# Decoder layer on eight cores: GpSimd makes the scan drives of odd state pairs, TensorE adds all weighed states

## The chip, the cores and the metric

The kernel runs on one Trainium2 chip as one program on its 8 cores. The cores exchange nothing. The metric is the device time of one launch in microseconds, taken at the slowest core; lower is better. The engines of a core are TensorE (PE in the rows, PEld for its weight loads), VectorE (DVE), ScalarE (ACT), GpSimd (POOL) and the queue of SyncE (SP), from which all DMAs of this kernel are issued.

## The reference

One decoder layer on x of shape (4, 512, 128): a Mamba block, causal self attention with 16 heads of 8, cross attention to a context of 154 tokens, and a mixture of 8 experts of width 512. The change lies in the Mamba block, which is, with 256 inner channels and 16 states:

```python
xz = jnp.einsum('bld,de->ble', x, W_in)
xin, z = jnp.split(xz, 2, axis=-1)
xc = _silu(_causal_depthwise_conv(xin.transpose(0, 2, 1), conv_w, conv_b)).transpose(0, 2, 1)
x_dbl = jnp.einsum('bld,de->ble', xc, W_xproj)
dt, Bm, Cm = jnp.split(x_dbl, [DT_RANK, DT_RANK + D_STATE], axis=-1)
dt = jax.nn.softplus(jnp.einsum('blr,rd->bld', dt, W_dt) + b_dt)
A = -jnp.exp(A_log)
def step(h, inp):
    dt_t, B_t, C_t, x_t = inp
    dA = jnp.exp(dt_t[..., None] * A)
    dBx = dt_t[..., None] * B_t[:, None, :] * x_t[..., None]
    h = dA * h + dBx
    return (h, jnp.sum(h * C_t[:, None, :], axis=-1))
_, ys = lax.scan(step, h0, xs)
y = (ys.transpose(1, 0, 2) + xc * Dp) * _silu(z)
return jnp.einsum('bld,de->ble', y, W_out)
```

## The kernel before

Two cores share a batch element. Each takes 512 tokens in two chunks of 256 (`c` = 0, 1) and returns the outputs of the second chunk; for the core with the first half of the tokens the first chunk is padding. Channels lie on the partitions, in `DT` = 2 tiles of 128. The 16 states are taken in 8 pairs (`p` = 0 to 7), so that the Mamba block is a chain of 16 steps, listed in `order`: (0,0) to (0,7), then (1,0) to (1,7). This text numbers them 0 to 15; "pair 6" is (0,6) and "pair 9" is (1,1).

For each pair five things are made:

- ScalarE's `decays` writes exp(dt*A) to `dA` (4 activations of 128x255, line 633), in a ring of 3.
- The drive dt*x*B: GpSimd (`diagonal`, L502) and ScalarE (L649) multiply the identity by columns of B into `diag`; TensorE's `drive` multiplies the turned u = dt*x (`uT`) by it, in 4 fp32 matmuls of 256 columns (L1193) into two PSUM banks. In the second chunk it also adds the last state of the first chunk, `carried` (L1198), which GpSimd makes (L525).
- VectorE's `scan` (L868) runs the recurrence over 128x1024 numbers from `dA` in the state buffer (SBUF) and the drive in PSUM into `hs`.
- TensorE's `spread_c` (L1210) lays C over all partitions in PSUM bank 4, and VectorE's `weigh` (L885) multiplies `hs` by it into `wy` (128x1024, a ring of 3).
- The weighed states are summed into PSUM bank 5. By the table `PE_SUMS` TensorE adds (`sum_states`, L1223, one fp32 matmul of 512 columns for each of the two states of a pair) state 0 of the even pairs and both states of pair 7; GpSimd adds the others into `ysum` (L520, 128x512), which TensorE adds at the chunk's end (L1230). The very last pair's two states are first added by VectorE (L972).

All engines run their instructions in the order written and wait for each other by semaphores. VectorE's order for pair k is scan k+1, weigh k; after weigh 0 stand the second chunk's steps (`steps_dt(1)`, L849, L852, L860), after weigh 9 the gate of the first chunk (`gate_y`), after weigh 11 `residual1(0)` and after weigh 12 `attn_xn(0)` (L830). VectorE splits B and C into three bf16 parts (`bc_parts`, L837 to L844) ahead of scan 0. TensorE's order for pair k is spread_c(k+1), drive(k+3), sum k. GpSimd's is diagonal(k+3), a piece of `late_constants` (constants of the attention stages), then its sums of pair k.

Behind the last sum come `gate_y(1)`, the output projection, attention and the experts, which the change leaves as they are, but for the place of a few instructions. `keep_busy(n, bank)` issues n matmuls on zeros that nobody reads.

## Time and profile before

| | us |
|---|---|
| median of 3 runs | 214.38 (213.52 to 215.12) |
| the profiled execution | 213.58 |
| its span on the slowest core (core 1) | 211.5 |
| spans of the 8 cores | 209.0 to 211.5 |
| TensorE busy | 189.7 |
| VectorE busy | 129.5 |
| ScalarE busy | 113.2 |
| GpSimd busy | 50.8 |

The span goes from the first to the last instruction of a core; 2.1 us of the profiled execution lie around it. Times in the rows below are microseconds from the span's start on core 1, if they are not marked ns. In a row of the timeline "x4" means that four records of the same kind in a row are merged: their first start and the time that they were busy. An fp32 matmul leaves two records. Records of TensorE overlap, so what a group costs is read from the start of one to the start of the next, not from its busy time. A name in brackets is what ended the idle time before the row. The 16 pairs lie between 25 and 92 us.

### The profile page before, as it was taken

The numbers are of one execution on the slowest core, as the hardware profiler recorded it, in microseconds if no ns is written. First come the engines' busy times: TensorE is split into PE (matmuls) and PEld (weight loads), VectorE is DVE, ScalarE is ACT, GpSimd is POOL, SyncE is SP. The second block draws the span as 40 slices with busy tenths as digits, with TensorE's granted clock in tenths as the row PEclk, the third lists the DMA queues.
The fourth block names the chain that finished last, engine by engine and source line by source line (L and its number), as shares of the span: only waits on it lengthen the run. The fifth ranks groups of instructions, "written<-read, shape, count | busy, mean of one in ns | idle before, by whom it ended". The sixth has DMA issues, their size and how long they took to land.

```text
span 211.5 us, 3449 instructions; the slowest of 8 cores (209.0 to 211.5 us)
## 1 busy us (share of the span) xinstructions
PE 189.7 (90%) x1250; PEld 123.9 (59%) x1250; DVE 129.5 (61%) x240; ACT 113.2 (54%) x249; POOL 50.8 (24%) x93
## 2 busy tenths in 40 slices
PE   7899957997699997897998999988899889999994
PEld 2545745655576875445664555534344455799994
DVE  2786798999958999964678974111693235211112
ACT  3579996396636441005785757832435731635350
POOL 6002414999993662700400000000000000000000
PEclk9999996999979999999999999999999999999999
DMA  4730000000004990145200000000000000000000
GB/s 86 185 138 0 3 3 0 0 2 0 0 3 163 291 335 7 32 56 51 55 19 1 1 4 1 3 0 0 3 2 2 3 0 3 0 0 0 3 2 25
DMA packets 5561, 7.84 MB, mean 37 GB/s; under 512 B 2255, under 2 KB 5161, under 8 KB 5161
## 3 DMA queue, kind: packets, MB, share of 16 engines
q1 hardware_dynamic: 5545, 7.63, 14.3%
q8 instruction: 10, 0.16, 0.3%
q14 instruction: 6, 0.05, 0.1%
HBM read 6.36 MB, written 0.13 MB: 31 GB/s over the span
## 4 chain that ended last, share of the span: by engine, by line
PE 58%; DVE 22%; POOL 6%; ACT 6%; issue 5%; DMA 1%; DVEq 0%; POOLq 0%; ACTq 0%
PE ps L1193 7%; PE ps L1564 7%; PE ps L1557 7%; DVE hs L868 6%; PE ps L1103 5%; DVE wy L885 3%; DVE negm L996 3%; PE ps L1339 3%; PE ps L1408 3%; PE ps L1223 3%; POOL ysum L520 2%; PE ps L1394 2%; PE ps L1365 2%; PE ps L1416 2%; DMA x_tok<-in_x 1%
## 5 line engine op out<-in xcount | busy, mean ns | idle before, releaser
L1193 PE MATMUL ps<-diag,uT 128*128 128x256 f32 x128 | 37.6, 423 | 2.9 <-POOL diag L502 2.9
L868 DVE TENSOR_TENSOR_SCAN hs<-dA,ps 128x1024 f32<-128x1024 f32 x16 | 36.5, 2283 | 5.6 <-PE ps L1193 5.4
L633 ACT ACTIVATE dA<-dts,a_neg 128x255 f32<-128x255 f32 x64 | 27.1, 494 | 10.0 <-DVE hs L868 10.0
L1103 PE MATMUL ps<-busy 128*128 128x512 bf16 x97 | 27.2, 405 | 1.2 <-DVE dA L816 1.2
L1193 PEld LDWEIGHTS ps<-diag,uT 128*128 128x128 f32 x128 | 23.6, 204 | 7.3 <-POOL diag L502 3.8
L520 POOL TENSOR_TENSOR ysum<-ysum,wy 128x512 f32<-128x512 f32 x16 | 20.4, 1272 | 9.7 <-DVE wy L885 8.8
L996 DVE TENSOR_REDUCE negm<-ps 128x1 f32<-128x384 f32 (+1 forms) x32 | 18.6, 619 | 4.1 <-PE ps L1366 3.9
L798 ACT ACTIVATE wy<-ps,cols 128x256 f32<-128x256 f32 x32 | 13.1, 469 | 13.0 <-PE ps L1564 11.3
L885 DVE TENSOR_TENSOR wy<-hs,ps 128x1024 f32<-128x1024 f32 x16 | 19.1, 1197 | 0.0
L756 ACT ACTIVATE hs<-ps 128x896 f32<-128x896 f32 x16 | 14.6, 915 | 7.1 <-PE ps L1396 7.0
L1564 PEld LDWEIGHTS ps<-w,wy 128*128 128x128 f32 x128 | 16.3, 192 | 0.8 <-issue 0.2
L1089 DVE SCALAR_TENSOR_TENSOR late<-ps,wte,late 128x128 f32<-128x128 f32 x16 | 4.9, 347 | 19.2 <-PE ps L1564 19.2
L1564 PE MATMUL ps<-w,wy 128*128 128x128 f32 x128 | 16.5, 276 | 0.0
L1103 PEld LDWEIGHTS ps<-busy 128*128 128x128 bf16 x97 | 9.4, 102 | 11.6 <-issue 4.1
L1557 PE MATMUL ps<-late,w 128*128 128x256 f32 x64 | 16.1, 382 | 0.0
L502 POOL TENSOR_TENSOR diag<-ident,bt 128x256 f32<-128x256 f32 x16 | 10.2, 641 | 24.7 <-ACT bt L608 14.8
L1014 DVE COPY spa<-ps 128x256 f32<-128x256 f32 x8 | 3.4, 425 | 15.8 <-PE ps L1514 9.3
L649 ACT ACTIVATE diag<-ident,bt 128x128 f32<-128x128 f32 x32 | 10.9, 388 | 2.9 <-PE ps L1193 2.8
L1210 PE MATMUL ps<-bcs,select 96*128 96x256 bf16 x32 | 6.1, 272 | 6.6 <-DVE wy L885 6.6
L1223 PE MATMUL ps<-wy,ident 128*128 128x512 f32 x22 | 11.5, 610 | 0.4 <-DVE wy L885 0.4
L1557 PEld LDWEIGHTS ps<-late,w 128*128 128x128 f32 x64 | 11.2, 191 | 1.1
L1365 PE MATMUL ps<-k_stack,q_stack 89*128 89x384 bf16 (+1 forms) x32 | 10.3, 356 | 0.4 <-DVE negm L996 0.2
(231 smaller groups left out, 299.3 us busy)
## 6 DMA issues: line engine op xcount, KB each, us to landing
w<-in_w SPq DMA_DIRECT2D x2, 2048.0 KB
mats<-in_mats SPq DMA_DIRECT2D x1, 1028.0 KB, 8.0
k_stack<-parts_k SPq DMA_DIRECT2D x11, 64.0 KB
k_stack<-parts_k SPq DMA_DIRECT2D x9, 38.5 KB
x_tok<-in_x SPq DMA_DIRECT2D x2, 128.0 KB, 2.9
w_in<-in_w_in SPq DMA_DIRECT2D x2, 128.0 KB, 3.2
rows<-in_rows SPq DMA_DIRECT2D x1, 196.0 KB, 7.9
out_x<-late SPq DMA_DIRECT2D x2, 64.0 KB, 1.6
```

What stands on the lines that cost most here:

```text
L520: pool_summed.by(pool.tensor_tensor(ysum[:, :, :], so_far, new, ALU.add), (c, p, n))
L633: last = nc.scalar.activation(dA[:, order.index((c, p)) % DA_RING, d, n, 1:CH], dts[:, c, d, 1:CH], ACT.Exp, scale=a_neg[:, d, 2 * p + n:2 ...
L756: probs.by(nc.scalar.activation(pth[:, h % PT_RING, :], psf[:, at:at + CAUSAL], ACT.Exp, scale=SCALE), h)
L868: last = nc.vector.tensor_tensor_scan(hs[:, p, :, :, :].rearrange("p d n t -> p (d n t)"), dA[:, k % DA_RING, :, :, :].rearrange("p d n t ...
L885: weighed.by(nc.vector.tensor_tensor(wy[:, k % W_RING, :, :, :].rearrange("p d n t -> p d (n t)"), hs[:, p, :, :, :].rearrange("p d n t -> ...
L996: s_max.by(nc.vector.tensor_reduce(negm[:, h // GH, i, h % GH:h % GH + 1], ps[:, n % MAX_RING, 0:CH + P * (i + 1)].unsqueeze(1), AX.X, ALU ...
L1103: mm(ps[:, bank, :], busy[:, 0:P], busy[:, :], start=True, stop=True)
L1193: last = mm(bank[:, :, tile(t)], uT[:, c, t, tile(d)], diag[:, k % DIAG_RING, 2 * t:2 * t + 2, :].rearrange("p n t -> p (n t)"), start=Tru ...
L1223: last = mm(two(ps[:, 5, :]), ident[:, :], wy[:, order.index((c, p)) % W_RING, :, n, :], start=(p == 0 and n == 0), stop=(p == PAIRS - 1 a ...
L1365: mm(ps[:, n % MAX_RING, 0:w], q_stack[0:KMAX, h, tile(i)], k_stack[0:KMAX, h, 0:w], start=True, stop=False)
L1557: up_ps.by(mm(ps[:, n // 2 % 4, chunk(n % 2)], w1[:, e, tile(f)], fxnT[:, :], start=True, stop=True), (e, f))
L1564: last = mm(ps[:, 4 + e % 2, tile(t)], h1[:, (e * FC + f) % H1_RING, tile(t)], w2[:, e, f, :], start=(f == 0), stop=(f == FC - 1))
```

## The change

GpSimd no longer adds states. It makes the drives of the odd pairs: TensorE lays B over all partitions (`spread_b`, 2 bf16 matmuls like spread_c's), ScalarE copies that to `hs` (`b_rows_copy`), and GpSimd multiplies it by u for each channel tile (`drive`, two multiplications of 128x512), in place where the scan reads and writes; for the second chunk a third small instruction adds the carried state. The scan of an odd pair then reads both of its inputs from SBUF. TensorE's `drive` is left for the even pairs. TensorE's `sum_states` adds both states of every pair. GpSimd also takes over the second chunk's steps and u from VectorE (`second_steps`; their relu goes to ScalarE, behind `softplus(1)`, which moves behind the decays of pair 2) and `attn_xn0`. The constants of the attention stages are written before the first pair (`wide_constants`), but for `picks_q` and `picks_k`; so the loads of the experts' weights, which wait for `pad_row` in SP's order, start earlier. The last pair is weighed in two halves, each of which TensorE can add for itself; VectorE's addition L972 goes. TensorE's `keep_busy` calls, the first gate, `turn_u(1)`, `project_out(0)`, `turn_xn(0)`, `project_kv(0)` and `values(0)` change their places; `project_out(1)` writes bank 4.

The core of the diff:

```diff
+        out_bank = lambda c: 4 if c else 6
-        c_bank = lambda c, p: DT * ((len(order) - 2) % DRIVE_RING) if (c, p) == order[-1] else 4
+        c_bank = lambda c, p: 0 if (c, p) == order[-1] else 4
+        by_pool = lambda c, p: order.index((c, p)) % 2 == 1
+        drive_bank = lambda c, p: DT * (order.index((c, p)) // 2 % DRIVE_RING)
+        b_bank = lambda c, p: 4 if (c, p) == order[1] else DT * ((order.index((c, p)) - B_AHEAD) // 2 % DRIVE_RING)
+        diag_at = lambda c, p: order.index((c, p)) // 2 % DIAG_RING
...
-        PE_SUMS = {(c, p): (0,) if (c, p) == order[-1] else (0, 1) if p == PAIRS - 1 else (0,) if p % 2 == 0 else () for c, p in order}
-        POOL_SUMS = {s: tuple(n for n in (1, 0) if n not in PE_SUMS[s] and s != order[-1]) for s in order}
...
-            def add_states(c, p):
-                pool.wait_ge(weighed.sem, weighed.at((c, p)))
-                for n in POOL_SUMS[c, p]:
-                    if p == 0:
-                        continue
-                    new = wy[:, order.index((c, p)) % W_RING, :, n, :]
-                    if p == 1 and n == POOL_SUMS[c, p][0]:
-                        if c:
-                            pool.wait_ge(pe_summed.sem, pe_summed.at((c - 1, PAIRS - 1)))
-                        so_far = wy[:, order.index((c, 0)) % W_RING, :, n, :]
-                    else:
-
-                        pool.wait_ge(pool_summed.sem, pool_summed.given)
-                        so_far = ysum[:, :, :]
-                    pool_summed.by(pool.tensor_tensor(ysum[:, :, :], so_far, new, ALU.add), (c, p, n))
+            def drive(c, p):
+                pool.wait_ge(b_sb.sem, b_sb.at((c, p)))
+                if c == 0:
+                    pool.wait_ge(dt_sb.sem, dt_sb.at((0, "u")))
+                else:
+                    pool.wait_ge(dt1_sb.sem, dt1_sb.at("u"))
+                b_rows = hs[:, p, 1, :, :]
+                times = lambda d: u[:, c, d, :].unsqueeze(1).to_broadcast([P, 2, CH])
+                pool_drive.by(pool.tensor_tensor(hs[:, p, 0, :, :], b_rows, times(0), ALU.mult), ((c, p), 1))
+                pool.wait_ge(pool_drive.sem, pool_drive.at(((c, p), 1)))
+                pool_drive.by(pool.tensor_tensor(b_rows, b_rows, times(1), ALU.mult), ((c, p), 2))
+                if c:
+                    pool.wait_ge(pool_drive.sem, pool_drive.at(((c, p), 2)))
+                    pool.wait_ge(carry.sem, carry.at(p))
+                    pool_drive.by(pool.tensor_tensor(hs[:, p, :, :, 0], hs[:, p, :, :, 0], carried[:, p, :, :], ALU.add), ((c, p), "carried"))
+
+            def second_steps():
+                pool.wait_ge(relu1.sem, relu1.at(DT - 1))
+                pool.wait_ge(soft.sem, soft.at((1, "ln")))
+                dt1_sb.by(pool.tensor_tensor(dts[:, 1, :, :], dts[:, 1, :, :], spa[:, :, :], ALU.add), "dt")
+                pool.wait_ge(dt1_sb.sem, dt1_sb.at("dt"))
+                pool.wait_ge(silu.sem, silu.at(("x", 1, 1)))
+                dt1_sb.by(pool.tensor_tensor(u[:, 1, :, :], dts[:, 1, :, :], xc[:, 1, :, :], ALU.mult), "u")
+
+            def attn_xn0():
+                pool.wait_ge(a_rstd.sem, a_rstd.at((0, "exp")))
...
+            wide_constants()
+            diagonal(*order[0])
+            diagonal(*order[2])
+            drive(*order[1])
+            CARRY_AT = {(0, 3): (0, 1), (0, 4): (2, 3), (0, 5): (4, 5), (0, 6): (6,), (0, 7): (7,)}
             for s in order:
-                if nxt(*s, DIAG_RING):
-                    diagonal(*nxt(*s, DIAG_RING))
-                late_constants(order.index(s))
-                add_states(*s)
-                if 4 <= order.index(s) < 4 + PAIRS // 2:
-                    carry_state(2 * (order.index(s) - 4))
-                    carry_state(2 * (order.index(s) - 4) + 1)
+                for p in CARRY_AT.get(s, ()):
+                    carry_state(p)
+                if nxt(*s, 3):
+                    if by_pool(*nxt(*s, 3)):
+                        drive(*nxt(*s, 3))
+                    else:
+                        diagonal(*nxt(*s, 3))
+                if s == (0, 0):
+                    second_steps()
+                if s == (0, 1):
+                    picks_q()
+                if s == (0, 3):
+                    picks_k()
+                if s == (1, 4):
+                    attn_xn0()
...
+            def b_rows_copy(c, p):
+                act.wait_ge(b_ps.sem, b_ps.at((c, p)))
+                if c:
+                    act.wait_ge(weighed.sem, weighed.at((0, p)))
+                    act.wait_ge(carry.sem, carry.at(p))
+                b_sb.by(nc.scalar.copy(hs[:, p, 1, :, :].rearrange("p n t -> p (n t)"), ps[:, b_bank(c, p), :]), (c, p))
...
-            diagonal(*order[1])
+            b_rows_copy(*order[1])
             decays(*order[1])
-            softplus(1)
+            b_rows_copy(*order[3])
             diagonal(*order[2])
             decays(*order[2])
+            softplus(1)
+            relu_steps()
             for s in order:
                 if nxt(*s, DA_RING):
-                    diagonal(*nxt(*s, DA_RING))
+                    if not by_pool(*nxt(*s, DA_RING)):
+                        diagonal(*nxt(*s, DA_RING))
                     decays(*nxt(*s, DA_RING))
+                if nxt(*s, B_AHEAD) and by_pool(*nxt(*s, B_AHEAD)):
+                    b_rows_copy(*nxt(*s, B_AHEAD))
...
+                states = hs[:, p, :, :, :].rearrange("p d n t -> p (d n t)")
+                if by_pool(c, p):
+                    dve.wait_ge(pool_drive.sem, pool_drive.at(((c, p), "carried" if c else 2)))
+                    driven = states
+                else:
+                    dve.wait_ge(drive_ps.sem, drive_ps.at((c, p)))
+                    driven = psf[:, drive_bank(c, p) * BANK:(drive_bank(c, p) + DT) * BANK]
+                scanned.by(nc.vector.tensor_tensor_scan(states, dA[:, k % DA_RING, :, :, :].rearrange("p d n t -> p (d n t)"),
+                                                        driven, 0.0, ALU.mult, ALU.add), (c, p))
...
+                if (c, p) == order[-1]:
+                    for n, step in enumerate(("half", (c, p))):
+                        weighed.by(nc.vector.tensor_tensor(wy[:, k % W_RING, :, n, :], hs[:, p, :, n, :],
+                                                           ps[:, c_bank(c, p), chunk(n)].unsqueeze(1).to_broadcast([P, DT, CH]), ALU.mult), step)
+                    return
...
                 weigh(*s)
-                if s == (1, 1):
+                if s == (1, 0):
                     gate_y(0)
                 if s == (1, 3):
                     residual1(0)
-                if s == (1, 4):
-                    attn_xn(0)
-            last_w = wy[:, (len(order) - 1) % W_RING, :, :, :]
-            dve.wait_ge(weighed.sem, weighed.at(order[-1]))
-            weighed.by(nc.vector.tensor_tensor(last_w[:, :, 0, :], last_w[:, :, 0, :], last_w[:, :, 1, :], ALU.add), "added")
             split_rest("k0", ps[:, 7, 256:512], "bk1")
-            values(0)
             gate_y(1)
...
+                if nxt(c, p) in pool_pairs and nxt(c, p) != order[1]:
+                    pe.wait_ge(b_sb.sem, b_sb.at(nxt(c, p)))
+                if back(c, p, 2 * DRIVE_RING):
+                    pe.wait_ge(scanned.sem, scanned.at(back(c, p, 2 * DRIVE_RING)))
+                elif k == 2:
...
+            def spread_b(c, p):
+                pe.wait_ge(bc_split.sem, bc_split.at((c, "p2")))
+                if (c, p) == order[1]:
+                    pe.wait_ge(consts.sem, consts.at(f"select{PARTS}"))
+                    pe.wait_ge(silu.sem, silu.at("z"))
+                elif (c, p) == order[3]:
+                    pe.wait_ge(xp_sb.sem, xp_sb.at((1, "dt")))
+                else:
+                    pe.wait_ge(scanned.sem, scanned.at(back(c, p, B_AHEAD)))
+                for n in range(2):
+                    at = 2 * p + n
+                    last = mm(ps[:, b_bank(c, p), chunk(n)], select[:, at:at + 1].to_broadcast([PARTS * 2 * N, P]), bcs[:, c, :], start=True, stop=True)
+                b_ps.by(last, (c, p))
...
             def sum_states(c, p):
-                if not PE_SUMS[c, p]:
-                    return
+                if (c, p) == order[0]:
+                    pe.wait_ge(relu1.sem, relu1.at(DT - 1))
                 if p == 0 and c:
                     pe.wait_ge(gated.sem, gated.at(c - 1))
-                if (c, p) == order[-1]:
-                    pe.wait_ge(weighed.sem, weighed.at("added"))
-                else:
-                    pe.wait_ge(weighed.sem, weighed.at((c, p)))
-                for n in PE_SUMS[c, p]:
+                for n in range(2):
+                    if (c, p) == order[-1] and n == 0:
+                        pe.wait_ge(weighed.sem, weighed.at("half"))
+                    else:
+                        pe.wait_ge(weighed.sem, weighed.at((c, p)))
                     last = mm(two(ps[:, 5, :]), ident[:, :], wy[:, order.index((c, p)) % W_RING, :, n, :], start=(p == 0 and n == 0),
-                              stop=(p == PAIRS - 1 and n == PE_SUMS[c, p][-1]))
+                              stop=(p == PAIRS - 1 and n == 1))
                 pe_summed.by(last, (c, p))
...
-            keep_busy(7, 4)
+            spread_b(*order[1])
+            spread_b(*order[3])
+            keep_busy(3, 0)
             turn_u(0)
             project_dt(1)
             drive(*order[0])
             spread_c(*order[0])
-            drive(*order[1])
             project_b(1)
             drive(*order[2])
             for s in order:
                 if nxt(*s):
                     spread_c(*nxt(*s))
-                    if nxt(*s) == order[-1]:
-                        keep_busy(6, 1)
+                if nxt(*s, B_AHEAD) and by_pool(*nxt(*s, B_AHEAD)):
+                    spread_b(*nxt(*s, B_AHEAD))
+                if nxt(*s, 3) and not by_pool(*nxt(*s, 3)):
+                    drive(*nxt(*s, 3))
                 if s == (1, 0):
-                    sum_states(0, PAIRS - 1)
-                if nxt(*s, 3):
-                    drive(*nxt(*s, 3))
-
-
+                    continue
                 if s == (1, 1):
                     sum_states(1, 0)
-                if s[1] == PAIRS - 1:
-                    if s == order[-1]:
-                        keep_busy(2, 1)
-                    add_pool_sum(s[0])
-                if s not in ((0, PAIRS - 1), (1, 0)):
-                    sum_states(*s)
+                if s == order[-3] or s == order[-2]:
+                    keep_busy(5, 1)
+                sum_states(*s)
                 if s[1] == 3:
                     add_dp(s[0])
-                if s == (0, 1):
+                if s == (0, 2):
                     turn_u(1)
-                if s == (1, 1):
+                if s == (1, 2):
                     project_out(0)
-                if s == (1, 4):
+                if s == (1, 5):
                     turn_xn(0)
-                if s == (1, 5):
+                if s == (1, 6):
                     project_kv(0)
             keep_busy(3, 1)
-            pe.wait_ge(v_sb.sem, v_sb.at(("v", CT - 1)))
             project_out(1)
```

On TensorE at the end of the last chunk, the order before, from sum 12 (`wy,ident`; `busy` is keep_busy, `bcs,select` spread_c, `xc` the transposes of turn_xn, `axnT` project_kv, `yz` the output projection):

```order
L1223 MATMUL ps<-wy,ident 128x512
L1098 MATMUL ps<-ident,xc 128x128 x2
L1210 MATMUL ps<-bcs,select 128x256 x2
L1268 MATMUL ps<-axnT,mats 128x256
L1270 MATMUL ps<-mats,axnT 128x128 x2
L1210 MATMUL ps<-bcs,select 128x256 x2
L1103 MATMUL ps<-busy 128x512 x6
L1223 MATMUL ps<-wy,ident 128x512
L1103 MATMUL ps<-busy 128x512 x2
L1230 MATMUL ps<-ysum,ident 128x512
L1223 MATMUL ps<-wy,ident 128x512
L1103 MATMUL ps<-busy 128x512 x3
```

The same place now, from spread_c(14):

```order
L1256 MATMUL ps<-bcs,select 128x256 x2
L1143 MATMUL ps<-busy 128x512 x5
L1283 MATMUL ps<-wy,ident 128x512 x2
L1138 MATMUL ps<-ident,xc 128x128 x2
L1256 MATMUL ps<-bcs,select 128x256 x2
L1143 MATMUL ps<-busy 128x512 x5
L1283 MATMUL ps<-wy,ident 128x512 x2
L1323 MATMUL ps<-axnT,mats 128x256
L1325 MATMUL ps<-mats,axnT 128x128 x2
L1283 MATMUL ps<-wy,ident 128x512 x2
L1143 MATMUL ps<-busy 128x512 x3
```

Behind spread_c(14) there were three matmuls of 512 fp32 columns (sum 14, the sum of GpSimd, sum 15); now there are six (sums 13, 14 and 15), and the transposes have moved behind it.

On GpSimd at the first pairs, before (`diag<-ident,bt` is a diagonal, `ysum` a sum, `k_stack`, `ctx` and `v1a` constants):

```order
L502 TENSOR_TENSOR diag<-ident,bt 128x256 x4
L467 MEMSET k_stack 96x1280
L468 MEMSET ctx 128x128
L502 TENSOR_TENSOR diag<-ident,bt 128x256
L470 MEMSET k_stack 32x16x77
L520 TENSOR_TENSOR ysum<-wy 128x512
L520 TENSOR_TENSOR ysum<-ysum,wy 128x512
L502 TENSOR_TENSOR diag<-ident,bt 128x256
L472 MEMSET k_stack 32x16x128
```

Now (`hs<-hs,u` is half of a drive, `dts` and `u` the second chunk's steps, `carried` the carried state):

```order
L507 TENSOR_TENSOR diag<-ident,bt 128x256 x2
L519 TENSOR_TENSOR hs<-hs,u 128x512
L521 TENSOR_TENSOR hs<-hs,u 128x512
L519 TENSOR_TENSOR hs<-hs,u 128x512
L521 TENSOR_TENSOR hs<-hs,u 128x512
L530 TENSOR_TENSOR dts<-dts,spa 128x512
L533 TENSOR_TENSOR u<-dts,xc 128x512
L507 TENSOR_TENSOR diag<-ident,bt 128x256
L491 MEMSET pick_q 128x16x8
L492 CAST pick_q<-ident 128x16x24
L519 TENSOR_TENSOR hs<-hs,u 128x512
L521 TENSOR_TENSOR hs<-hs,u 128x512
```

Right behind its first two diagonals GpSimd now has four multiplications of 128x512, the drives of pairs 1 and 3, and then the two instructions of the second chunk's steps; before, it had two more diagonals and constants there.

## Rows read from the trace of the kernel before

**Rows 1.** Page, its first line.

```profile
span 211.5 us, 3449 instructions; the slowest of 8 cores (209.0 to 211.5 us)
```

**Rows 2.** Chain of waits from 25 to 93 us, its shares by line.

```profile
by line: DVE hs L868 19.5%; PE ps L1193 18.9%; issue 10.1%; DVE wy L885 9.9%; PE ps L1223 8.4%; POOL ysum L520 7.7%; POOL diag L502 3.4%; PE ps L1230 2.6%; POOL v1a L474 2.6%; DVE xc L830 2.1%; PE ps L1210 1.6%; PE ps L1198 1.5%; POOL k_sta
```

**Rows 3.** Timeline of VectorE: start, busy us, line, operation, shapes.

```profile
25.05 4.65 DVE L868 TENSOR_TENSOR_SCAN hs<-dA,ps 128x1024 f32<-128x1024 f32 x2 [0.49 <-PE ps L1193]
29.62 0.85 DVE L849 TENSOR_SCALAR dts<-ps,cols 128x256 f32<-128x256 f32 x2
...
37.24 2.29 DVE L868 TENSOR_TENSOR_SCAN hs<-dA,ps 128x1024 f32<-128x1024 f32 x1 [0.81 <-PE ps L1193]
...
75.62 0.41 DVE L899 TENSOR_TENSOR x<-x_tok,ps 128x256 f32<-128x256 f32 x1
...
76.88 2.29 DVE L868 TENSOR_TENSOR_SCAN hs<-dA,ps 128x1024 f32<-128x1024 f32 x1
79.08 1.20 DVE L885 TENSOR_TENSOR wy<-hs,ps 128x1024 f32<-128x1024 f32 x1
80.19 1.54 DVE L830 TENSOR_SCALAR xc<-x,amv,ars 128x128 f32<-128x128 f32 x2
...
83.85 1.19 DVE L885 TENSOR_TENSOR wy<-hs,ps 128x1024 f32<-128x1024 f32 x1
...
91.78 0.69 DVE L894 TENSOR_TENSOR yz<-ps,sz 128x512 f32<-128x512 f32 x1 [0.74 <-PE ps L1223]
```

**Rows 4.** Timeline of TensorE.

```profile
33.27 0.42 PE L1210 MATMUL ps<-bcs,select 96*128 96x256 bf16 x2 [3.76 <-DVE wy L885]
...
38.05 1.89 PE L1193 MATMUL ps<-diag,uT 128*128 128x256 f32 x8
39.78 0.60 PE L1098 MATMUL ps<-ident,u 128*128 128x128 f32 x4
...
61.59 0.59 PE L1193 MATMUL ps<-diag,uT 128*128 128x256 f32 x2
...
63.76 1.02 PE L1230 MATMUL ps<-ysum,ident 128*128 128x512 f32 x2
64.62 0.38 PE L1210 MATMUL ps<-bcs,select 96*128 96x256 bf16 x2
64.84 1.88 PE L1223 MATMUL ps<-wy,ident 128*128 128x512 f32 x4
```

**Rows 5.** Windows: busy us of each engine in a stretch, then granted clock.

```profile
33.30:37.20 3.90, 3.90 (x11) 3.11 (x12) 3.13 (x2) 2.15 (x6) 2.32 (x3) 0.56 0.00 0
```

**Rows 6.** Single instructions of VectorE and GpSimd that overlap, and the lines' spread (min/median/max ns).

```profile
20.27 0.98 DVE L856 SCALAR_TENSOR_TENSOR u<-dts,cols,xc 128x512 f32<-128x512 f32 x1
...
31.30 0.69 DVE L860 TENSOR_TENSOR u<-dts,xc 128x512 f32<-128x512 f32 x1
...
L502 POOL TENSOR_TENSOR diag<-ident,bt x16: 605/612/1056, 20.1 to 78.4; 128x256 f32<-128x256 f32 x16
...
L830 DVE TENSOR_SCALAR xc<-x,amv,ars x4: 342/344/1286, 80.2 to 95.9; 128x128 f32<-128x128 f32 x4
...
80.36 1.30 POOL L520 TENSOR_TENSOR ysum<-ysum,wy 128x512 f32<-128x512 f32 x1 [1.38 <-DVE wy L885]
```

**Rows 7.** Timeline of ScalarE and VectorE ahead of scan 0, and ScalarE's copy.

```profile
22.19 0.68 ACT L649 ACTIVATE diag<-ident,bt 128x128 f32<-128x128 f32 x2
...
23.51 0.28 DVE L841 CAST bcs<-bcr 32x256 bf16<-32x256 f32 x1
...
40.42 0.59 ACT L624 COPY uT<-ps 128x512 f32<-128x512 f32 x1 [3.36 <-PE ps L1098]
```

**Rows 8.** Timeline of TensorE at the end of the last chunk.

```profile
85.19 0.38 PE L1210 MATMUL ps<-bcs,select 96*128 96x256 bf16 x2 [1.05 <-DVE wy L885]
...
86.50 1.46 PE L1103 MATMUL ps<-busy 128*128 128x512 bf16 x6
...
88.41 1.13 PE L1223 MATMUL ps<-wy,ident 128*128 128x512 f32 x2 [0.44 <-DVE wy L885]
```

195 lines of the change are left out of this document (92 added, 103 removed).

## The prediction

> **What bounds the kernel now.** I read the page's first line for the span [rows 1], then the chain of waits from 25 to 93 us, where all the edits lie [rows 2]. No engine holds that chain alone. VectorE's scan L868 has 19.5% of it, TensorE's drive L1193 18.9%, GpSimd's sum L520 7.7%. Behind 92 us both kernels run the same instructions, so I look for one number: when the second gate (L894) starts, 91.78 us before [rows 3].
>
> The timeline of VectorE gives the pace [rows 3]. From a scan's start to its weigh's are 2.20 us (76.88 to 79.08), from there to the next instruction 1.11 (79.08 to 80.19): 3.31 us a pair, 53.0 for 16. From scan 0 (25.05) to the second gate 66.7 us pass, so 13.7 are other work and waits. Of these the change removes: the second chunk's steps 2.4 (L849 at 29.62 to L860's end at 31.99 [rows 3, 6]), attn_xn(0) 1.5 [rows 3], and the last addition, 0.7 like L860 of the same size [rows 6]. Together 4.6 us, if nothing else is late.
>
> TensorE is what can be late. Its prices at full clock [rows 4]: a spread 0.22 (64.62 to 64.84), an fp32 matmul of 512 columns 0.86 (63.76 to 64.62), a drive 1.73 (38.05 to 39.78), with its carry 2.17 (61.59 to 63.76). A weigh's signal reaches it 1.34 after the weigh's start (83.85 to 85.19 [rows 3, 8]).
>
> **The change part by part.** *TensorE's work*, from spread_c(1) to the last sum. Before: 15 spreads 3.3, drives 5 x 1.73 + 8 x 2.17 = 26.0, 13 sums of one state 11.2, 8 fillers of 0.22 (1.46 us for six with their overlap [rows 8]) 1.8: 42.3. After: 21 spreads 4.6, drives 2 x 1.73 + 4 x 2.17 = 12.1, 32 sums 27.5, 10 fillers 2.2: 46.4. Unchanged are 4.4 (two add_dp, project_out and project_kv, each the columns of one sum, 0.9; turn_u and turn_xn, estimated from their columns, 0.8). So TensorE has 46.7 us before and 50.8 after, 4.1 more: the drives that go are worth less than the sums that come. VectorE's 15 pairs take 50 us and its gate and residual 2 more: the two are level, and each wait of TensorE now counts.
>
> *The tail.* From weigh 13 to the second gate were 7.93 us (83.85 to 91.78 [rows 3]). Now TensorE has behind weigh 13: 1.34, two spreads 0.44, 10 fillers 2.2, sums 13 to 15 5.2, transposes 0.2 and project_kv 0.9, and 0.2 until the gate: 10.5 us, 2.5 more. Before, three matmuls of sums stood there and TensorE idled 0.44 [rows 8]. Sum 15 is thus late by its queue (sum 14 ends some 2 us after the last weigh's halves are there); the two halves bring nothing.
>
> *Ahead of scan 0: GpSimd against VectorE.* Two rows overlap where both engines read two tensors from SBUF [rows 6]. L856, 512 columns, takes 0.98 where L860 takes 0.69, and it ends as late as the diagonal that runs at its start demands; the next diagonal takes 1.056 instead of 0.612. The second L830 takes 1.286 instead of 0.344, while L520 runs from 80.36 on. The scans and weighs, one operand of which is in PSUM, never change (2.28 to 2.29). I take it that they wait whole instructions for one another. The Trainium skill (SBUF — State Buffer, "Who interferes with whom") states it: a VectorE instruction with two SBUF inputs, or in a 2-port mode, and a GpSimd instruction that reads SBUF exclude each other. By that rule the odd scans too would exclude GpSimd; no row here has such a scan.
>
> ScalarE copies B for pair 1 where it began a diagonal, 22.19, for 0.59 [rows 7]; GpSimd's drives start at 22.85. VectorE's cast L841 wants to start at 23.51 [rows 7], L842 and L844 follow; each reads SBUF alone, and scan 0 stands behind them. GpSimd has four multiplications of 128x512 in a row, each 1.27 (1.30 at 80.36, with a short wait). If the engines alternate, the three wait for three of these: L841 until 24.1, L842 until 25.4, L844 until 26.7, and scan 0 starts at 27.1 instead of 25.05: +2.05. Bounds: 0, if the short ones slip through, and +3.3, if GpSimd keeps its turn for all four. I take 2.05, since L856 waited for one instruction and no more.
>
> *Pairs 0 to 7.* Scan 1 29.3 (GpSimd's drive 3 ends at 28.2), weigh 0 31.5, scan 3 35.9 (before 37.24 [rows 3]). TensorE has been idle since 28 us, as it was for 3.76 us before 33.27, and then had a granted clock of 0.56 for 3.9 us, most of it at 1.2 instead of 2.4 GHz [rows 4, 5]: spread_c(1) starts at 32.85 and 1.9 us are lost. Then B for pair 7 comes behind sum 1 (41.0), ScalarE's copy and first_decays behind that, and GpSimd's carry stands ahead of its diagonal 6: it reaches the carry at 42.4, scan 5 starts at 42.6 and shuts it out to 44.8; diagonal 6 is ready at 45.65, TensorE's drive 6 at 47.55, and scan 6 waits 1.65 us for it. TensorE, with 2.1 us idle here, stays behind from now on: sum 7 ends at 62.6, while weigh 8 is done at 61.5. GpSimd itself fits: in two pairs (6.6 us) it needs two multiplications, a diagonal and a carry, 3.5, and an odd scan leaves it 4.4. A scan from SBUF alone is taken to cost what one with a PSUM operand does, as L894 (one) and L860 (none) both take 0.69 [rows 3, 6]; bounds -0.1 and +0.1 each. A multiplication of a drive is taken at 1.27 like L520 of its size; twice a diagonal of half the size (0.61) gives 1.22. A copy in ScalarE (0.59) stands for two activations (0.68 [rows 7]), so ScalarE gains.
>
> *The chunk's border.* The gate now stands behind weigh 8 and waits for sum 7: 62.75, scan 10 at 63.45. TensorE has then nothing until weigh 9 (67.0), 4.0 us, as long as the gap before 33.27; I take the same price, clock halved, 1.9 us lost. Drive 12 is ready at 71.5 and scan 12 waits 1.4; sums 8 and 9 stand ahead of spread_c(11), so weigh 11 starts at 75.2 instead of 73.7; sum 10 and project_out end at 77.8, and the residual behind weigh 11 waits 1.6. It takes 1.26 (75.62 to 76.88 [rows 3]); scan 13 starts at 79.2 (before 76.88), weigh 13 at 84.7, and the gate at 84.7 + 10.45 = 95.15.
>
> The wide constants are written from 8 to 17 us, where GpSimd is idle; the longest time for which they can hold VectorE's short instructions is covered by its waits there. The experts' weights are loaded 45 us earlier, beside no other transfer. values(0) moves into VectorE's wait for the second norm. All 0.
>
> **The sum.** 95.15 - 91.78 = +3.4 us on the profiled execution, 211.5 + 2.1 = 213.6: 217.0. The median of the runs shown is 0.8 higher, so the change against it may read smaller. As a check by TensorE alone: 32.85 + 50.8 + half clock 3.8 + idle 2.1, 4.0 and 1.3 (before weigh 13) + 0.2 = 95.05.
>
> **The rivals.** *(A) Forecast, 217.0, chance 0.40.* A measurement here tells about 1% (2.1 us) from no change.
>
> *(B) The clock stays whole at the border.* 1.9 us less: 215.1. For it: the gap is one of 4.0 us and TensorE was full before. Against: the gap ahead of 33.27. 0.12.
>
> *(C) The short instructions slip through ahead of scan 0*, and all later ones contend: 215.0. 0.08.
>
> *(D) Other side: GpSimd and VectorE hardly exclude each other.* Then scan 0 starts at 25.05, diagonal 6 is ready at 41.4, ahead of its use, and the waits of 2.05 and 1.65 go; TensorE's other waits keep them from adding up fully. I get the gate at 91.15 with the half clock at the border, and 89.25 without: 213.0 (no change) or 211.1 (faster). It decides at the border: if TensorE keeps the clock there and sum 7 ends before 60 us, the saved 4.6 us of VectorE come out ahead of the tail's 2.5. Against it speak L856, L502 and L830 [rows 6]; for it, that none of them is a scan. 0.12 for 213.0, 0.17 for 211.1.
>
> *(E) GpSimd holds up the scans.* If in each odd pair a multiplication is under way when the scan comes, each of 8 scans waits 0.64 on average, 5.1 us, of which the waits for drive 6 and the gate swallow 2: 220.0. For it: GpSimd reaches drive 9 at the very time of scan 7 (51.6). 0.11.
>
> **How the numbers follow.** Slower by over 1%: A and E, 0.51. Within 1%: B, C, the first of D, 0.32. Faster by over 1%: 0.17. The range 211.5 to 219.8 leaves out a part of the fast case and a part of E.
>
> **What would show it.** Right: the gate near 95; scan 0 near 27, with L841, L842 and L844 of before's lines far longer than 0.28 to 0.42; drives on GpSimd that last over 2 us where an odd scan runs; sum 14 starting over 1 us behind weigh 14's end; TensorE idle some 4 us behind the first gate, then at half clock. Wrong: scan 0 at 25, GpSimd's multiplications all at 1.27 us, or TensorE waiting for VectorE behind weigh 14.

## The result, and the profile after

The changed kernel takes 225.3 us (median of 4 runs) beside 214.6 (4 runs): 1.046 times the time of before, 95% interval 1.037 to 1.054. The profiled execution took 225.5. A program on all eight cores now and then falls into a slower state, as one of these four runs did (239.6 us); every ratio here is that of the other runs, so it can differ a little from the quotient of the medians. The forecast was 217.0 with a range to 219.8: the direction was right, and the size was missed by 8.3 us.

The page's first lines, the slowest core (core 3):

```profile
span 223.5 us, 3355 instructions; the slowest of 8 cores (218.0 to 223.5 us)
PE 194.1 (87%) x1222; PEld 120.1 (54%) x1222; DVE 131.5 (59%) x234; ACT 112.9 (51%) x243; POOL 62.3 (28%) x91
```

The steps of the forecast from scan 0 to the second gate, one by one, are in the timelines. VectorE's timeline on core 3 (start, duration, line, operation; in brackets the idle time ahead and who ended it). The scan is now L918, weigh L932 and L929, the gate L941, the residual L946:

```profile
23.87 1.19 DVE L891 CAST bcs<-bcr 32x256 bf16<-32x256 f32 x1
25.09 1.25 DVE L892 CAST bcm<-bcr 32x256 bf16<-32x256 f32 x1
26.37 1.44 DVE L894 TENSOR_TENSOR bcs<-bcr,bcm 32x256 bf16<-32x256 f32 x1
27.85 2.29 DVE L918 TENSOR_TENSOR_SCAN hs<-dA,ps 128x1024 f32<-128x1024 f32 x1
30.05 2.68 DVE L918 TENSOR_TENSOR_SCAN hs<-dA,hs 128x1024 f32<-128x1024 f32 x1
...
48.66 2.29 DVE L918 TENSOR_TENSOR_SCAN hs<-dA,ps 128x1024 f32<-128x1024 f32 x1 [1.45 <-PE ps L1237]
...
60.04 3.27 DVE L918 TENSOR_TENSOR_SCAN hs<-dA,hs 128x1024 f32<-128x1024 f32 x1
...
64.66 0.69 DVE L941 TENSOR_TENSOR yz<-ps,sz 128x512 f32<-128x512 f32 x1 [0.24 <-PE ps L1283]
...
73.20 2.29 DVE L918 TENSOR_TENSOR_SCAN hs<-dA,ps 128x1024 f32<-128x1024 f32 x1 [1.23 <-PE ps L1237]
76.78 1.22 DVE L932 TENSOR_TENSOR wy<-hs,ps 128x1024 f32<-128x1024 f32 x1 [1.30 <-PE ps L1256]
79.61 0.42 DVE L946 TENSOR_TENSOR x<-x_tok,ps 128x256 f32<-128x256 f32 x1 [1.61 <-PE ps L1297]
...
86.39 1.20 DVE L932 TENSOR_TENSOR wy<-hs,ps 128x1024 f32<-128x1024 f32 x1
...
96.78 0.69 DVE L941 TENSOR_TENSOR yz<-ps,sz 128x512 f32<-128x512 f32 x1 [1.17 <-PE ps L1283]
```

The three short instructions of B and C's parts, 0.28 to 0.42 us before, last 1.19 to 1.44, and scan 0 starts at 27.85. Core 3 is one of two on which it starts so late (27.9); on the others it starts at 26.2 to 26.6, beside 24.3 to 25.1 before, a shift of 1.8 by the medians (forecast 2.05). The waits at the chunk's border are, on this core, those forecast: 1.23 for drive 12 (1.4), 1.30 for spread_c(11) (1.5), 1.61 for the residual (1.6). From weigh 13 (86.39) to the second gate (96.78) 10.39 us pass (10.45). Over the eight cores the median start of the second gate goes from 90.07 to 94.00, +3.9, where +3.4 was forecast.

GpSimd on the same core, beside the first odd scans:

```profile
22.29 1.27 POOL L519 TENSOR_TENSOR hs<-hs,u 128x512 f32<-128x512 f32 x1 [1.10 <-ACT hs L662]
23.64 1.27 POOL L521 TENSOR_TENSOR hs<-hs,u 128x512 f32<-128x512 f32 x1
24.87 1.32 POOL L519 TENSOR_TENSOR hs<-hs,u 128x512 f32<-128x512 f32 x1
26.27 1.27 POOL L521 TENSOR_TENSOR hs<-hs,u 128x512 f32<-128x512 f32 x1
...
30.66 3.14 POOL L533 TENSOR_TENSOR u<-dts,xc 128x512 f32<-128x512 f32 x1
...
37.11 3.31 POOL L521 TENSOR_TENSOR hs<-hs,u 128x512 f32<-128x512 f32 x1
...
43.91 2.59 POOL L507 TENSOR_TENSOR diag<-ident,bt 128x256 f32<-128x256 f32 x1
```

Each of the long VectorE instructions ends 0.15 to 0.27 us behind the end of one of GpSimd's four multiplications. An odd scan, which now reads both inputs from SBUF, does the same to GpSimd: the two multiplications of 128x512 that start 0.6 us behind scan 1 and 0.03 behind scan 3 last 3.14 and 3.31 us instead of 1.27, and the diagonal behind the start of scan 5 lasts 2.59 instead of 0.61. And GpSimd holds back a scan in turn: 2.68 and 3.27 above where a free one takes 2.28. The Trainium skill (SBUF — State Buffer, "Who interferes with whom") says that a VectorE instruction with two SBUF inputs and a GpSimd instruction that reads SBUF exclude each other; for odd scans, of which the trace of before had none, this trace now agrees.

TensorE on core 3:

```profile
33.99 0.58 PE L1256 MATMUL ps<-bcs,select 96*128 96x256 bf16 x2 [5.85 <-DVE wy L932]
46.56 1.99 PE L1237 MATMUL ps<-diag,uT 128*128 128x256 f32 x8 [1.68 <-POOL diag L507]
68.81 0.47 PE L1256 MATMUL ps<-bcs,select 96*128 96x256 bf16 x2 [3.64 <-DVE wy L932]
...
111.34 0.48 PE L1415 MATMUL ps<-k_stack,q_stack 89*128 89x384 bf16 x1 [3.90 <-issue]
```

and the windows behind the three waits that matter (the last three figures of a row are the granted clock, the DMA share and GB/s):

```profile
34.00:38.00 4.00, 4.00 (x8) 1.75 (x9) 4.00 (x3) 2.96 (x10) 3.58 (x5) 0.50 0.02 5
68.80:72.40 3.60, 3.60 (x12) 2.96 (x13) 3.17 (x2) 0.76 (x2) 2.61 (x2) 0.53 0.02 5
112.00:117.00 5.00, 5.00 (x31) 2.94 (x30) 2.41 (x4) 2.05 (x3) 0.00 (x0) 0.53 0.47 41
```

The first two rows are as forecast: idle, then mostly 1.2 instead of 2.4 GHz. The last wait, and the half clock behind it, are in no step of the forecast. L1415 (L1365 in before) is the matmul with which the self-attention begins; I call it the attention's start. In before, core 1 comes to it without a wait:

```profile
102.41 0.33 PE L1365 MATMUL ps<-k_stack,q_stack 89*128 89x384 bf16 x1
```

So do six of its other cores (core 5 waits 1.08 us). Now TensorE waits 2.9 to 4.7 us ahead of it on every core, and the bracket names no engine: the program waits there for copies by DMA. The DMA queue has it. `k_stack` is the stack of k's parts that this matmul reads, and SP copies it there once the first chunk's keys (`project_kv(0)`) are cut into parts:

```profile
95.11 2.09 SPq L379 DMA_DIRECT2D k_stack<-parts_k  x3
97.24 1.27 SPq L418 DMA_DIRECT2D k_stack<-parts_k  x2
98.56 12.14 SPq L379 DMA_DIRECT2D k_stack<-parts_k  x15
```

Of the last row six are those of the first chunk's keys; the other nine are for the cross attention, and this matmul doesn't wait for them. In before (core 1, the window ends at 98 us):

```profile
86.54 2.11 SPq L371 DMA_DIRECT2D k_stack<-parts_k  x3
...
92.70 3.90 SPq L371 DMA_DIRECT2D k_stack<-parts_k  x6
```

There five of the eleven copies are issued ahead of the gate, and six once VectorE has made the other parts, right behind it. Now all eleven go out in a row, and the attention starts, with its wait, 15.2 to 17.0 us behind the first issue on the eight cores, 8.5 to 10.3 behind the last. In before the last is issued at 95.98, and TensorE comes to the attention's start 6.43 us later and finds the copies there: they were hidden behind the end of the scan chain and the work behind the gate. The change moves `project_kv(0)` from behind sum 13 to behind sum 14. With the slower chain it runs at 91.21 instead of 83.69 by the medians.

So of the 10.1 us by which the median core's span grew (209.75 to 219.9), 3.9 arise up to the second gate, 3.3 from there to the attention's start (100.72 to 107.91, +7.2), and 2.9 behind it: from the attention's start to the end every core of before takes 109.0 us, every core now 110.5 to 113.2.

### The profile page after: what moved, and what is told of

It is laid out like the page before. It is cut to its first block, busy times and chain, and to the rows that moved or that the text cites. A ratio compares the mean times of both kernels' runs of the same rounds, so it can differ in the third digit from the quotient of the medians.

```text
span 223.5 us, 3355 instructions; the slowest of 8 cores (218.0 to 223.5 us)
## 1 busy us (share of the span) xinstructions
PE 194.1 (87%) x1222; PEld 120.1 (54%) x1222; DVE 131.5 (59%) x234; ACT 112.9 (51%) x243; POOL 62.3 (28%) x91
## 4 chain that ended last, share of the span: by engine, by line
PE 53%; DVE 10%; issue 3%; ACT 2%; DVEq 0%; ACTq 0%
PE ps L1615 6%; PE ps L1608 6%; PE ps L1283 6%; PE ps L1143 5%; PE ps L1389 3%; DVE negm L1036 3%; PE ps L1458 3%; PE ps L1415 3%; PE ps L1237 2%; PE ps L1444 2%; PE ps L1466 2%; PE ps L1402 1%; DVE negm L1081 1%; PE ps L1472 1%; PE ps L1563 1%
## 5 line engine op out<-in xcount | busy, mean ns | idle before, releaser
L1283 PE MATMUL ps<-wy,ident 128*128 128x512 f32 x64 | 31.6, 621 | 0.0
L1143 PE MATMUL ps<-busy 128*128 128x512 bf16 x95 | 26.2, 398 | 1.2 <-DVE dA L866 1.2
L918 DVE TENSOR_TENSOR_SCAN hs<-dA,hs 128x1024 f32<-128x1024 f32 x8 | 20.6, 2574 | 0.0
L1237 PE MATMUL ps<-diag,uT 128*128 128x256 f32 x64 | 18.8, 422 | 1.7 <-POOL diag L507 1.7
L918 DVE TENSOR_TENSOR_SCAN hs<-dA,ps 128x1024 f32<-128x1024 f32 x8 | 18.2, 2281 | 2.7 <-PE ps L1237 2.7
L932 DVE TENSOR_TENSOR wy<-hs,ps 128x1024 f32<-128x1024 f32 x15 | 17.9, 1196 | 1.7 <-PE ps L1256 1.7
L1283 PEld LDWEIGHTS ps<-wy,ident 128*128 128x128 f32 x64 | 12.1, 199 | 9.4 <-issue 8.2
L662 ACT COPY hs<-ps 128x512 f32<-128x512 f32 x8 | 4.7, 582 | 22.3 <-PE ps L1270 22.3
L1415 PE MATMUL ps<-k_stack,q_stack 89*128 89x384 bf16 (+1 forms) x32 | 11.1, 383 | 4.3 <-issue 3.9
L521 POOL TENSOR_TENSOR hs<-hs,u 128x512 f32<-128x512 f32 x8 | 14.1, 1758 | 0.6
L1237 PEld LDWEIGHTS ps<-diag,uT 128*128 128x128 f32 x64 | 11.7, 203 | 3.5 <-POOL diag L507 2.0
L519 POOL TENSOR_TENSOR hs<-hs,u 128x512 f32<-128x512 f32 x8 | 10.2, 1277 | 10.4 <-ACT hs L662 10.1
```

The costliest lines, as they stand in the source:

```text
L521: pool_drive.by(pool.tensor_tensor(b_rows, b_rows, times(1), ALU.mult), ((c, p), 2))
L918: scanned.by(nc.vector.tensor_tensor_scan(states, dA[:, k % DA_RING, :, :, :].rearrange("p d n t -> p (d n t)"), driven, 0.0, ALU.mult, AL ...
L932: weighed.by(nc.vector.tensor_tensor(wy[:, k % W_RING, :, :, :].rearrange("p d n t -> p d (n t)"), hs[:, p, :, :, :].rearrange("p d n t -> ...
L1143: mm(ps[:, bank, :], busy[:, 0:P], busy[:, :], start=True, stop=True)
L1237: last = mm(bank[:, :, tile(t)], uT[:, c, t, tile(d)], diag[:, diag_at(c, p), 2 * t:2 * t + 2, :].rearrange("p n t -> p (n t)"), start=Tru ...
L1283: last = mm(two(ps[:, 5, :]), ident[:, :], wy[:, order.index((c, p)) % W_RING, :, n, :], start=(p == 0 and n == 0), stop=(p == PAIRS - 1 a ...
```

## The experiments

Times are medians; a ratio is that to runs of the kernel before in the same session (214.9, 214.5 and 215.0 us). The first four ask what the missed 8 us are.

**project_kv(0) and its transposes (turn_xn) earlier in the changed kernel**

```
-                if s == (1, 5):
+                if s == (1, 4):
                     turn_xn(0)
-                if s == (1, 6):
                     project_kv(0)
```

> After with turn_xn(0) and project_kv(0) both behind pair 12 on TensorE instead of behind pairs 13 and 14. Theory 1 (the copies of k0 by DMA, which start with project_kv(0), set the start of the first max_self, and the clock falls in that wait): project_kv(0) near 87 instead of 94 us, so the 3.9 us of idle ahead of the first L1415 and the half clock behind it go, and the second gate comes 0.9 us earlier: 217 to 219 us. Theory 2 (the loss is in the pairs and their sums; the copies are hidden): only the 0.9 us of project_kv(0) leave the tail: 224 us.

Measured: 218.3, ratio 1.017 (1.012 to 1.022). On its core 3 the SP queue issues the first copies at 86.10, and TensorE comes to them without a wait at 104.29:

```profile
86.10 2.12 SPq L379 DMA_DIRECT2D k_stack<-parts_k  x3
```

```profile
104.29 0.33 PE L1414 MATMUL ps<-k_stack,q_stack 89*128 89x384 bf16 x1
```

The median gate stays where it was (94.10 after 94.00), the wait is at most 0.6 us, and all eight cores take 109.0 behind the attention's start. By the medians 7.0 of the missed 8.3 us are the place of these two steps, by the ratios (1.046 and 1.017) 6.2. What is left, 218.3, is 1.3 over the forecast.

**project_kv(0) later in the kernel before**

```
-                if s == (1, 5):
+                if s == (1, 6):
                     project_kv(0)
```

> Before with project_kv(0) behind pair 14's sum instead of behind pair 13's, nothing else. Theory 1: project_kv(0) starts 3.9 us later (89.3 instead of 85.4), the first max_self 3.5 to 4 us later than 102.4, with a wait of TensorE in front of it and perhaps half clock behind: 218 to 221 us. Theory 2: 0.9 us more in the tail at most, 214.5 to 215.5 us.

Measured: 221.3, ratio 1.027 (1.018 to 1.036): nothing but the place of this one step costs before 6.4 us by the medians, 5.9 by the ratio. The attention's start waits on each core, 2.4 to 3.3 us; on core 6

```profile
107.86 0.48 PE L1365 MATMUL ps<-k_stack,q_stack 89*128 89x384 bf16 x1 [2.81 <-issue]
```

and behind it 111.5 to 112.0 us pass instead of 109.0.

**Fillers ahead of the wait for k's copies, in the changed kernel.** `keep_busy(16, 7)` in front of the waits of the attention's start.

> After with 16 matmuls on zeros (3.5 us) ahead of the wait for the copies of k0. Theory 1: the wait stays (the first max_self at 111.3 as before), the half clock behind it (0.53 from 112 to 117) goes, which tells its price: 2 to 3 us less, 222 to 223.5 us. Theory 2: 3.5 us more, since TensorE was ready: 228 us.

Measured: 222.4, ratio 1.034 (1.029 to 1.040). On core 4:

```profile
107.03 3.62 PE L1143 MATMUL ps<-busy 128*128 128x512 bf16 x15
111.78 0.32 PE L1415 MATMUL ps<-k_stack,q_stack 89*128 89x384 bf16 x1 [1.14 <-issue]
```

```profile
112.00:117.00 5.00, 5.00 (x51) 3.27 (x50) 3.46 (x6) 3.60 (x6) 0.00 (x0) 1.00 0.51 42
```

The attention still starts 14.5 us behind the gate by the medians (13.9 without the fillers, 11.1 with project_kv(0) early), but the clock is whole behind it and all cores take 109.0. So by the medians the half clock cost 2.9 of the 7.0 us and the wait itself the other 4.1 (by the ratios 2.5 and 3.7).

**Only the sums: the kernel before with all states added by TensorE**

```
-(0, 1) if p == PAIRS - 1 else (0,) if p % 2 == 0 else ()
+(0, 1)
```

and `add_pool_sum` does nothing; the drives stay TensorE's.

> Before with all states added by TensorE (GpSimd adds none; the last pair keeps its addition by VectorE); drives stay on TensorE for all pairs. If TensorE's 0.86 us a sum is what binds, 17 more sums (30 instead of 13, minus nothing) are 14.6 us of work, of which the idle 6 us and the waits for GpSimd's diagonals behind its sums take 7 to 8: 220 to 222 us. If GpSimd's lateness was what bound the pairs before, it is even: 213 to 216 us.

Measured: 220.7, ratio 1.027 (1.022 to 1.032). Its median gate is at 97.08, 7 us behind before's. So TensorE does set the pace once it has these sums. With the rest of the change the gate comes at 94.00, 3.1 earlier; that it is the drives on GpSimd that give this back was not tried by itself.

The next four take the forecast's own terms, one at a time, on the kernel with `project_kv(0)` moved, in which TensorE waits at most 0.6 us for k's copies. That kernel ran in the session before, so the ratios say more than the difference of two times.

**GpSimd starts pair 1's drives after VectorE's short instructions**

```
             diagonal(*order[2])
+            pool.wait_ge(bc_split.sem, bc_split.at((1, "p2")))
             drive(*order[1])
```

> This and the next three start from the changed kernel with turn_xn(0) and project_kv(0) both behind pair 12, which ran at 218.3. Here GpSimd also waits for VectorE's last copy of bc_parts(1) before it starts the drives of pair 1. Theory 1 (those short VectorE instructions are long because GpSimd's four multiplications alternate with them): they take 0.28 to 0.45 us again, scan 0 starts 1.5 to 2 us earlier (near 25.0 on most cores), scan 1 waits up to 1 us for its drive, and the time is 216.5 to 217.5. Theory 2 (they are long for another reason, as TensorE or ScalarE behind them): they stay over 1 us and the time stays 218 to 219.

Measured: 217.0, ratio 1.013 (1.011 to 1.015). On core 2:

```profile
22.85 0.28 DVE L892 CAST bcs<-bcr 32x256 bf16<-32x256 f32 x1
...
23.49 0.42 DVE L895 TENSOR_TENSOR bcs<-bcr,bcm 32x256 bf16<-32x256 f32 x1
24.39 2.29 DVE L919 TENSOR_TENSOR_SCAN hs<-dA,ps 128x1024 f32<-128x1024 f32 x1 [0.49 <-PE ps L1238]
27.11 2.87 DVE L919 TENSOR_TENSOR_SCAN hs<-dA,hs 128x1024 f32<-128x1024 f32 x1 [0.43 <-issue]
```

The old durations are back and scan 0 starts at 24.6 by the median instead of 27.1, which shows the contention. Of these 2.5 us the time shows 1.3, by the ratios 0.9, and the intervals of the two ratios overlap, so that the gain in time is not shown. Scan 1 waits for its drive and is itself held up (2.87), and four of the eight cores have the late diagonal of which the next run tells.

**The diagonal ahead of the carries on GpSimd.** In each pair `diagonal(*nxt(*s, 3))` stands ahead of the loop over `carry_state`, the drives of odd pairs stay behind it.

> GpSimd makes the next diagonal ahead of the carries, not behind them. Theory 1 (diagonal 6 is late only because a carry that waits for an odd scan stands ahead of it, and TensorE never regains the 1.7 us): TensorE's wait ahead of drive 6 and scan 6's 1.45 us wait go, and the time is 216.5 to 217.5. Theory 2 (the lost time is given back, since TensorE idles 3.6 us behind the first gate anyway): the waits go and the time stays within 0.5 of 218.3.

Measured: 216.4, ratio 1.010 (1.007 to 1.012), as theory 1 had it; the waits of TensorE ahead of drive 6 and of scan 6 are gone on all cores. The profiles say more than the time. Six profiled kernels have the change with the carries first and no fillers ahead of spread_c(1); of their 48 cores 16 have the late diagonal, here none of eight. Eleven of the 16 are the cores of these kernels whose granted clock was 0.66 from 17 to 22 us and whose scan 0 was late by that (below, in the part on the prediction); each such core has it. Which of the others has it hangs on little, as two cores of the kernel with fillers at the border (below) show, core 0 and then core 7:

```profile
42.59 0.36 POOL L544 TENSOR_TENSOR carried<-first_decay,hs 128x4 f32<-128x4 f32 x2 [2.48 <-ACT first_decay L684]
42.90 0.61 POOL L507 TENSOR_TENSOR diag<-ident,bt 128x256 f32<-128x256 f32 x1
...
42.64 0.35 POOL L544 TENSOR_TENSOR carried<-first_decay,hs 128x4 f32<-128x4 f32 x2 [3.11 <-ACT first_decay L684]
42.95 2.59 POOL L507 TENSOR_TENSOR diag<-ident,bt 128x256 f32<-128x256 f32 x1
```

Scan 5 starts at 43.39 on core 0, behind the diagonal's start, and at 42.80 on core 7, ahead of it. From scan 0 to the second gate core 0 takes 64.2 us and core 7 67.2 (cores 1 and 5, late too, 66.7). 2.5 to 3.0 us hang on who comes first, and the time of eight cores is that of the slowest.

**No fillers ahead of the last sums.** The two `keep_busy(5, 1)` are gone.

> The two times five filler matmuls ahead of the last sums are left out; nothing reads what they write. Theory 1 (they stand in the tail's queue and buy nothing): weigh 13 to the second gate takes 2.2 us less than in the kernel that this starts from, and the time is 216 to 216.5. Theory 2 (they keep the clock up): the clock behind weigh 13 falls below 1.00, the sums take up to twice as long, and the time is 218 or more.

Measured: 217.5, ratio 1.016 (1.014 to 1.018). Between both theories: the clock stays at 1.00 behind weigh 13, and from there to the gate core 0 takes 8.30 us (82.51 to 90.81) where core 3 of the kernel it starts from took 9.74 (84.05 to 93.79). The 2.2 us of fillers were worth 1.4, for TensorE now waits for weigh 14 with its last matmuls:

```profile
87.07 3.70 PE L1283 MATMUL ps<-wy,ident 128*128 128x512 f32 x8 [0.45 <-DVE wy L932]
```

Of that the time shows 0.8, by the ratios 0.3, and the intervals of the two ratios overlap: a gain in time is not shown. From the gate to the end seven cores take 120.3 to 120.9 us, where the kernel it starts from took 119.5 to 120.3. Five of the seven wait 0.3 to 0.7 us at the attention's start: k's copies take a part back. Five take 0.8 to 1.2 us more behind it, where the granted clock falls once more near the end (to 0.82 in 195 to 200 us on cores 4 and 5); two cores of the run with GpSimd's later start have the same fall, so the missing fillers are not its cause alone.

**Fillers in the gap at the chunk's border**

```
                 if s == (1, 0):
+                    keep_busy(14, 6)
                     continue
```

> Fourteen filler matmuls of TensorE where pair 8's B would have been spread, in the 3.7 us in which TensorE has nothing behind the first gate. Theory 1 (the idle time there halves the clock for the work of pairs 10 to 12, and the residual and weigh 11 wait for that): the granted clock behind 66 us is 1.00, the waits of scan 12 and of the residual shrink by 1 to 2 us together, and the time is 216 to 217. Theory 2 (VectorE has slack there, or the fillers are in the way): within 0.5 of 218.3 or above it.

Measured: 213.8, ratio 0.996 (0.993 to 1.000): with this the kernel is as fast as before. TensorE on core 2, then its window, and the same window in the kernel it starts from (core 0):

```profile
60.82 3.19 PE L1143 MATMUL ps<-busy 128*128 128x512 bf16 x14
64.73 0.38 PE L1256 MATMUL ps<-bcs,select 96*128 96x256 bf16 x2 [0.72 <-DVE wy L932]
```

```profile
66.00:72.00 6.00, 6.00 (x23) 3.35 (x22) 5.02 (x4) 0.72 (x2) 1.24 (x2) 1.00 0.00 0
```

```profile
66.00:72.00 6.00, 6.00 (x17) 4.18 (x16) 4.21 (x3) 0.00 (x0) 1.62 (x1) 0.62 0.00 0
```

Scan 12 no longer waits, weigh 11 waits 0.98 instead of 1.3 to 2.1; the residual's 1.61 stays. On cores without the late diagonal the way from scan 0 to the gate falls from 66.7 to 64.2 by the medians, 2.5 us; on those with it, as the forecast had it, from 68.2 to 66.7, 1.5 us. The forecast priced this half clock at 1.9. The times differ by more, 4.5. The record has the spans of the cores of every run: in each of the four runs of the kernel it starts from the slowest core is 1.9 to 3.7 us above the median core, in six of the ten here at most 1.1. A part of the 4.5 may be that fewer of the runs here have such a core; I take the profiles' 1.5 to 2.5 for the term.

Last, four combinations, to see whether the terms add up. All have `project_kv(0)` behind pair 12 and the fillers at the border.

**With eighteen more fillers ahead of spread_c(1)** (`keep_busy(18, 7)` behind `drive(*order[2])`):

> The kernel with fillers behind the first gate (213.8), and eighteen more in the 5 us that TensorE idles ahead of spread_c(1). Theory 1 (TensorE is the engine that is late in pairs 1 to 7, so the half clock there costs what it costs at the border): spread_c(1) and the sums behind it run at a granted clock of 1.00, the waits of VectorE up to the first gate shrink, and the time is 211.5 to 212.5. Theory 2 (GpSimd's late diagonal of pair 6 sets the pace there and wipes out what TensorE gains): the clock is 1.00, TensorE's wait for diagonal 6 grows by what was gained, and the time is 213.3 to 214.3.

Measured: 214.6, ratio 0.998 (0.996 to 1.001). The clock in 27 to 37 us is 1.00 on the four cores that had it whole from 17 to 22 us, yet the way from scan 0 to the gate is 64.2 to 64.4 there, as without them. Theory 2 was right that nothing is won, and wrong on the reason: the diagonal was late on none of the eight cores. VectorE has no wait between scan 0 and the first gate (core 1). The gate waits 1.06 us for sum 7, and TensorE's work up to there starts with spread_c(8), 1.34 us behind the start of weigh 7, as soon as its signal is there: VectorE sets the pace of these pairs.

**With the diagonal first and without the last fillers:**

> turn_xn(0) and project_kv(0) behind pair 12, the fillers behind the first gate, the diagonal ahead of the carries, and no fillers ahead of the last sums. Alone, on the kernel with the moved project_kv(0) (218.3), they measured -4.5, -1.9 and -0.8. Theory 1 (they lie one behind the other in time and add up): 211 to 212, 1 to 1.6% faster than the kernel before. Theory 2 (the waits share one slack: VectorE becomes the bound once two of them are gone): 213 to 214, no difference from before.

Measured: 212.4, ratio 0.987 (0.984 to 0.990). All eight cores take 62.7 us from scan 0 to the gate, and their spans lie within 0.9 us. By the ratios the three terms give 6.5 us together and 6.4 one by one: they add up, though the time is 0.4 over theory 1's range.

**And GpSimd's later start:**

> As the one above, and GpSimd waits for the last copy of bc_parts(1) before the drives of pair 1, which measured -1.3 alone. Theory 1 (adds up): 209.8 to 211, scan 0 near 24.5. Theory 2 (scan 1 waits for its drive, and the two seconds at the start are given back there): as the one above, within 0.4.

Measured: 211.8, ratio 0.985 (0.982 to 0.988), scan 0 at 24.8 by the median, 2.2 earlier. The median span falls by 1.8 (209.35 to 207.55), the time by 0.5 only, since one core has the granted clock of 0.66 at its start and ends at 209.3; the intervals of the two ratios overlap. The spans speak for theory 1, the time for neither.

**And the fillers ahead of spread_c(1), every edit in:**

> As the one above, and eighteen fillers ahead of spread_c(1), so that every edit is in. With the diagonal of pair 6 in time, TensorE alone can be late in pairs 1 to 7. Theory 1: half a microsecond to 1.5 less than the one above, 209 to 210.5, over 1.5% faster than the kernel before. Theory 2 (VectorE sets the pace there): within 0.4 of the one above.

Measured: 210.7, ratio 0.979 (0.975 to 0.982): 2.1% faster than the kernel before. The first line of its page:

```profile
span 208.6 us, 3399 instructions; the slowest of 8 cores (207.0 to 208.6 us)
```

Here the early fillers seem to pay, 1.1 us, though the intervals just touch: all cores take 62.8 to 63.0 us from scan 0 to the gate, where four of the kernel above took 63.5 to 64.6.

## Why the prediction was wrong

The mechanisms up to the second gate were right, and most sizes with them:

- *GpSimd against VectorE ahead of scan 0.* Forecast +2.05, measured +1.8 by the medians, by the very alternation described; GpSimd's later start, which brings back the 0.28 and 0.42 us, shows the cause. Rivals C and D fall.
- *Odd scans shut GpSimd out.* Seen (3.14, 3.31, 2.59 us). The forecast had them unharmed themselves; on core 3 three of them lose 0.4, 0.9 and 1.0, 2.3 us in all. That is rival E's mechanism, at less than half of its 5.1.
- *Diagonal 6 late.* TensorE waits 1.68 us and scan 6 1.45 (forecast 1.65), but on two of eight cores, those where scan 0 starts latest. The forecast took as certain a race that it had at 0.2 us itself (42.4 against 42.6).
- *The chunk's border.* The gap is 3.64 us (4.0), the clock behind it 0.53 on the slowest core and 0.50 to 0.66 on all, the three waits within 0.2 us. The price of the half clock was 1.5 us on cores with the late diagonal, as forecast here, and 2.5 on the others; 1.9 lies between. Rival B falls.
- *The tail.* 10.39 us (10.45). The split of the last pair brings nothing, as forecast.
- *TensorE as the bound.* The kernel before with the sums alone shows it: its gate is 7.0 us later.

On core 3 the gate comes at 96.78, 1.6 us behind the forecast's 95.15: 0.75 of it are there at scan 0, 0.9 arise on the way. By the medians of the cores it is 3.9 us later than before; with `project_kv(0)` moved the whole kernel measured 218.3, so these steps carry an error of 1.3 us. The rows were read on core 1, which with core 7 takes 66.7 us from scan 0 to the gate; the other six take 65.1. Part of the error may be that the slowest core has mishaps of its own: on cores 1 and 3 the granted clock was 0.66 from 17 to 22 us, ahead of scan 0, and scan 0 started 1.3 us later than on the others. Before's profile has no such core; the version of before with `project_kv(0)` later, which runs the same code up to there, has three, so it isn't the change's doing. Over the 14 profiles 23 of 112 cores have it. Why is open, and what share of the 1.3 it has too.

The step that failed is the premise: "Behind 92 us both kernels run the same instructions, so I look for one number: when the second gate (L894) starts". The instructions are the same, their data no longer come at the same time. In the tail I had counted `project_kv(0)` as 0.9 us of TensorE, and not asked what it starts: ScalarE's and VectorE's parts, and SP's copies, eleven of which in a row take 15 to 17 us from the first issue to their reader. Before, project_kv(0) stood 6.4 us ahead of the gate (85.41 and 91.78 on core 1), and TensorE came to the copies about when they had landed; one core of eight already waited. Now it stands 2.8 us ahead (93.98 and 96.78 on core 3), and TensorE waits 2.9 to 4.7 us. The 2.9 us behind the attention's start follow from that: TensorE idles, and starts the attention at half clock. So the term of the sum for everything behind the gate, put at nothing, measured 6.2 us in the profiles by the medians (10.1 less 3.9), and with the two steps earlier in TensorE's order the way from the gate to the end is that of before again (119.7 us by the medians, after 125.8). The move stands in the diff in two lines; what it costs is decided by the DMAs that the moved step starts.
